# Second graph layer: project both messages before the neighbour sum, and constant products in TensorE's waits

### Which function is being tuned?

```python
def _L1_gnn_ref(x, adj, W, b):
    Din = x.shape[-1]
    Wi, Wj = (W[:, :Din], W[:, Din:])
    mi = jnp.einsum('bkd,od->bko', x, Wi)
    mj = jnp.einsum('bkd,od->bko', x, Wj)
    a = adj.astype(x.dtype)
    deg = a.sum(axis=1)
    out = deg[None, :, None] * (mi + b) + jnp.einsum('ij,bjo->bio', a, mj)
    return out
...
h = jnp.maximum(_layernorm(x, axis=-1), 0.0)
x = x + _L1_gnn_ref(h, adj, L1_gnn_W, L1_gnn_b)
```

### What was edited?

In the second stage h itself is transposed and split. TensorE multiplies it by the second half of the weights, that product is split into a high and a low part, and two fp32r products of 512 columns by the adjacency matrix sum the neighbours, one step later. The product with the first half of the weights goes to its own bank; VectorE multiplies it by the degree as it adds it to x, and adds the neighbours' sum in a second pass. Apart from that, 30 products of constants are put ahead of TensorE's first work, and products of 512 bf16 columns of constants at places in the first two and the last five steps of the third stage; nothing reads their results.

```diff
-        adjT = sb("adjT", [N, N])
+        adjT = sb("adjT", [N, N], F32R)
...
-                hd = sb_1("hd", [N, 2, G, D])
-                hdT_hi, hdT_lo, ahT_hi, ahT_lo = [sb_1(name, [N, 2, KC, G, N], F32R) for name in ("hdT_hi", "hdT_lo", "ahT_hi", "ahT_lo")]
+                hT1_hi, hT1_lo = [sb_1(name, [N, 2, KC, G, N], F32R) for name in ("hT1_hi", "hT1_lo")]
+                mj_hi, mj_lo = [sb_1(name, [N, 2, G, D], F32R) for name in ("mj_hi", "mj_lo")]
...
-                dve.wait_ge(pre[1].h, 1)
-                nc.vector.tensor_scalar(hd[:, 0], h[:, 0], deg[:, :], None, ALU.mult).then_inc(hd_ready, 1)
...
             def step1(at):
-                pre_dve(dve, 1, at)
                 f, g, p = at.group(0)
                 b, gb, pb = at.group(1)
+                d, gd, pd = at.group(2)
+                pre_dve(dve, 1, at)
+                if d:
+                    dve.wait_ge(mi_full, gd + 1)
+                    dve.wait_ge(pre[1].bias, gd + 1)
+                    nc.vector.scalar_tensor_tensor(x_group(gd), bank[4 + pd][:, :].rearrange("p (c d) -> p c d", c=G), deg[:, :], x_group(gd),
+                                                   ALU.mult, ALU.add).then_inc(mi_added, 1)
                 stats_written(dve, 1, at)
                 if f:
-                    for ready, hi, lo, b0 in ((hdT_ready, hdT_hi, hdT_lo, 0), (ahT_ready, ahT_hi, ahT_lo, 2)):
-                        dve.wait_ge(ready[0], g + 1)
-                        nc.vector.tensor_tensor(lo[:, p], bank[b0 + p][:, :].rearrange("p (k c n) -> p k c n", k=KC, c=G),
-                                                hi[:, p].bitcast(FP32), ALU.subtract).then_inc(ready[1], 1)
+                    dve.wait_ge(pre[1].norm, g * 4 + 4)
                 moments_dve(1, at)
-                n, gn, pn = at.group(-1)
-                if n:
-                    dve.wait_ge(pre[1].h, gn + 1)
-                    if positive(gn - 1):
-                        dve.wait_ge(hdT_full, gn - 1)
-                    nc.vector.tensor_scalar(hd[:, pn], h[:, pn], deg[:, :], None, ALU.mult).then_inc(hd_ready, 1)
+                if f:
+                    dve.wait_ge(hT1_high, g + 1)
+                    if positive(g - 1):
+                        dve.wait_ge(mi_full, g - 1)
+                    nc.vector.tensor_tensor(hT1_lo[:, p], bank[p][:, :].rearrange("p (k c n) -> p k c n", k=KC, c=G),
+                                            hT1_hi[:, p].bitcast(FP32), ALU.subtract).then_inc(hT1_low, 1)
+                if d:
+                    dve.wait_ge(amj_full, gd + 1)
+                    dve.wait_ge(mi_added, gd + 1)
+                    nc.vector.tensor_tensor(x_group(gd), bank[6 + pd][:, :].rearrange("p (c d) -> p c d", c=G), x_group(gd),
+                                            ALU.add).then_inc(pre[1].x, 1)
+                if b:
+                    dve.wait_ge(mj_high, gb + 1)
+                    if positive(gb - 1):
+                        dve.wait_ge(amj_full, gb - 1)
+                    nc.vector.tensor_tensor(mj_lo[:, pb], bank[2 + pb][:, :].rearrange("p (c d) -> p c d", c=G),
+                                            mj_hi[:, pb].bitcast(FP32), ALU.subtract).then_inc(mj_low, 1)
                 if isinstance(at.t, int) and 1 <= at.t <= 3:
                     lo, w, hi = ((wf_lo[:, :, DH:2 * DH], wh_f[:, :, :], wf_hi[:, :, DH:2 * DH]), (flat(ffn1_lo), flat(ffn1), flat(ffn1_hi)),
                                  (flat(ffn2_lo), flat(ffn2), flat(ffn2_hi)))[at.t - 1]
                     dve.wait_ge(w_hi, at.t)
                     nc.vector.tensor_tensor(lo, w, hi.bitcast(FP32), ALU.subtract).then_inc(w_lo, 1)
-                if b:
-                    dve.wait_ge(o1_full, gb + 1)
-                    dve.wait_ge(pre[1].bias, gb + 1)
-                    nc.vector.tensor_tensor(x_group(gb), bank[4 + pb][:, :].rearrange("p (c d) -> p c d", c=G), x_group(gb),
-                                            ALU.add).then_inc(pre[1].x, 1)
...
             def step1(at):
                 f, g, p = at.group(0)
-                if f:
-                    act.wait_ge(hdT_full, g + 1)
+                b, gb, pb = at.group(1)
+                if f:
+                    act.wait_ge(hT1_full, g + 1)
                     if positive(g - 1):
-                        act.wait_ge(o1_full, g - 1)
-                    nc.scalar.copy(hdT_hi[:, p], bank[p][:, :].rearrange("p (k c n) -> p k c n", k=KC, c=G)).then_inc(hdT_ready[0], 1)
-                    act.wait_ge(ahT_full, g + 1)
-                    nc.scalar.copy(ahT_hi[:, p], bank[2 + p][:, :].rearrange("p (k c n) -> p k c n", k=KC, c=G)).then_inc(ahT_ready[0], 1)
+                        act.wait_ge(mi_full, g - 1)
+                    nc.scalar.copy(hT1_hi[:, p], bank[p][:, :].rearrange("p (k c n) -> p k c n", k=KC, c=G)).then_inc(hT1_high, 1)
+                if b:
+                    act.wait_ge(mj_full, gb + 1)
+                    if positive(gb - 1):
+                        act.wait_ge(amj_full, gb - 1)
+                    nc.scalar.copy(mj_hi[:, pb], bank[2 + pb][:, :].rearrange("p (c d) -> p c d", c=G)).then_inc(mj_high, 1)
                 n, gn, _ = at.group(-1)
                 if n and positive(gn - 1) or isinstance(gn, int) and NG <= gn < NG + 2:
-                    act.wait_ge(ahT_full, gn - 1)
+                    act.wait_ge(hT1_full, gn - 1)
...
+            pe.wait_ge(pool_setup, 1)
+            for _ in range(30):
+                nc.tensor.matmul(bank[0][:, 0:N], ones_r[:, :], ones_r[:, :], start=True, stop=True)
...
             def step1(at):
                 f, g, p = at.group(0)
                 b, gb, pb = at.group(1)
-                if f:
-                    pe.wait_ge(hd_ready, g + 1)
+                d, gd, pd = at.group(2)
+
+                def message(dst, first):
+                    for c in range(G):
+                        for k in range(KC):
+                            for src, w in ((hT1_hi, w1T_hi), (hT1_hi, w1T_lo), (hT1_lo, w1T_hi)):
+                                last = nc.tensor.matmul(dst[:, c * D:(c + 1) * D], src[:, pb, k, c, :], w[:, first + k, :],
+                                                        start=(k == 0 and src is hT1_hi and w is w1T_hi), stop=(k == KC - 1 and src is hT1_lo))
+                    return last
+
+                if f:
+                    pe.wait_ge(pre[1].h, g + 1)
                     if positive(g - 1):
-                        pe.wait_ge(hdT_ready[1], g - 1)
-                    transpose_group(bank[p], hd[:, p]).then_inc(hdT_full, 1)
-                    if isinstance(g, int) and g == 1:
+                        pe.wait_ge(hT1_low, g - 1)
+                    transpose_group(bank[p], h[:, p]).then_inc(hT1_full, 1)
+                if b:
+                    if isinstance(gb, int) and gb == 0:
                         pe.wait_ge(pre[0].x, NG)
-                    if positive(g - 1):
-                        pe.wait_ge(ahT_ready[1], g - 1)
-                    for k in range(KC):
-                        for c in range(G):
-                            last = nc.tensor.matmul(bank[2 + p][:, (k * G + c) * N:(k * G + c + 1) * N], h[:, p, c, k * N:(k + 1) * N],
-                                                    adjT[:, :], start=True, stop=True)
-                    last.then_inc(ahT_full, 1)
+                    pe.wait_ge(hT1_low, gb + 1)
+                    if positive(gb - 1):
+                        pe.wait_ge(mj_low, gb - 1)
+                    message(bank[2 + pb], KC).then_inc(mj_full, 1)
+                if d:
+                    pe.wait_ge(mj_low, gd + 1)
+                    if positive(gd - 1):
+                        pe.wait_ge(pre[1].x, gd - 1)
+                    for part in (mj_hi, mj_lo):
+                        last = nc.tensor.matmul(bank[6 + pd][:, :], adjT[:, :], part[:, pd].rearrange("p c d -> p (c d)"),
+                                                start=part is mj_hi, stop=part is mj_lo)
+                    last.then_inc(amj_full, 1)
                 if b:
-                    pe.wait_ge(hdT_ready[1], gb + 1)
-                    pe.wait_ge(ahT_ready[1], gb + 1)
                     if positive(gb - 1):
-                        pe.wait_ge(pre[1].x, gb - 1)
-                    for c in range(G):
-                        for k in range(2 * KC):
-                            src_hi, src_lo = (src[:, pb, k % KC, c, :] for src in ((hdT_hi, hdT_lo) if k < KC else (ahT_hi, ahT_lo)))
-                            o = bank[4 + pb][:, c * D:(c + 1) * D]
-                            nc.tensor.matmul(o, src_hi, w1T_hi[:, k, :], start=(k == 0), stop=False)
-                            nc.tensor.matmul(o, src_hi, w1T_lo[:, k, :], start=False, stop=False)
-                            last = nc.tensor.matmul(o, src_lo, w1T_hi[:, k, :], start=False, stop=(k == 2 * KC - 1))
-                    last.then_inc(o1_full, 1)
+                        pe.wait_ge(mi_added, gb - 1)
```

(32 more changed lines are left out.)

### Where does the old version spend its time?

One profiled execution on the slowest core, in us unless ns is written; L12 is line 12 of the kernel. 1 busy time (PEld: TensorE's weight loads), 2 busy tenths in 40 slices (PEclk: granted clock), 3 DMA queues, 4 the chain that ended last, 5 costly groups with the idle time before them and its releaser, 6 DMA issues.

```text
span 1442.6 us, 32369 instructions
## 1 busy us (share of the span) xinstructions
PE 1372.7 (95%) x11669; PEld 1238.8 (86%) x11733; DVE 1133.1 (79%) x2732; ACT 1012.6 (70%) x3245; POOL 357.6 (25%) x684
## 2 busy tenths in 40 slices
PE   7999999999989998899999999999999999999974
PEld 6888888888879997788998889889898888988973
DVE  5788888777758776678888888888888888887764
ACT  5888888888855545667777776777777777777743
POOL 2222222222226663103122221221212212121111
PEclk9999999999989999999999999999999999999997
DMA  7500000000000000000000000000000000000000
GB/s 252 172 2 2 2 2 2 2 2 2 2 1 1 2 1 1 1 2 2 16 8 16 9 8 16 9 16 8 9 16 9 16 8 9 16 9 13 12 15 22
DMA packets 23999, 25.68 MB, mean 18 GB/s; under 512 B 1952, under 2 KB 23200, under 8 KB 23712
## 3 DMA queue, kind: packets, MB, share of 16 engines
q1 hardware_dynamic: 23120, 23.54, 5.1%
q10 hardware_dynamic: 720, 0.07, 0.0%
HBM read 15.21 MB, written 8.39 MB: 16 GB/s over the span
## 4 chain that ended last, share of the span: by engine, by line
PE 78%; ACT 14%; issue 4%; DVE 3%; DMA 0%; POOL 0%; SPq 0%; ACTq 0%; DVEq 0%; POOLq 0%
PE bank L1530 10%; PE bank L1502 7%; PE bank L1328 6%; PE bank L1515 4%; PE bank L1351 4%; PE bank L1429 4%; PE bank L1298 4%; PE bank L1603 3%; PE bank L1562 3%; PE bank L1336 3%; PE bank L1416 2%; PE bank L1407 2%; PE bank L1462 2%; PE bank L1464 2%; PE bank L1463 2%
## 5 line engine op out<-in xcount | busy, mean ns | idle before, releaser
L1003 ACT ACTIVATE probs<-bank,negtop 128x128 f32<-128x128 f32 x512 | 185.6, 413 | 48.6 <-DVE negtop L717 48.6
L1530 PE MATMUL bank<-wout_hi,headsT_hi 128*128 128x258 f32 x512 | 153.8, 300 | 0.0
L1530 PE MATMUL bank<-wout_lo,headsT_hi 128*128 128x258 f32 x512 | 145.1, 283 | 0.0
L1530 PE MATMUL bank<-wout_hi,headsT_lo 128*128 128x258 f32 x512 | 144.9, 283 | 0.0
L309 POOL TENSOR_TENSOR var_eps<-mv,eps_tile 128x2 f32<-128x2 f32 x96 | 35.5, 370 | 432.5 <-DVE mv L295 432.5
L1515 PE MATMUL bank<-probsT,whs 128*128 128x128 f32 x1024 | 138.0, 279 | 0.2 <-ACT probsT L1175 0.2
L1003 ACT ACTIVATION_READ_ACCUMULATOR probs<-bank,negtop 128x1 f32 x512 | 129.1, 252 | 0.0
L1515 PEld LDWEIGHTS bank<-probsT,whs 128*128 128x128 f32 x1024 | 126.0, 194 | 0.9 <-ACT probsT L1175 0.4
L783 DVE TENSOR_TENSOR headsT_lo<-em,headsT_hi 128x512 fp32r<-128x512 f32 x128 | 110.9, 866 | 6.7 <-ACT headsT_hi L1155 5.6
L533 POOL TENSOR_TENSOR var_y<-mv_y,eps_tile 128x2 f32<-128x2 f32 x32 | 6.8, 211 | 436.5 <-DVE mv_y L907 436.5
L325 ACT ACTIVATE h<-x_all,shift,rstd 128x256 f32<-128x256 f32 x192 | 104.9, 597 | 8.1 <-POOL shift L315 8.0
(11 more groups left out here) (250 smaller groups left out, 4559.5 us busy)
## 6 DMA issues: line engine op xcount, KB each, us to landing
x_all<-in_x SPq DMA_DIRECT2D x32, 256.0 KB, 2.8
out_x<-x_all SPq DMA_DIRECT2D x32, 256.0 KB, 2.1
wh<-in_L_gnn_W_heads SPq DMA_DIRECT2D x2, 512.0 KB, 8.7
a_heads<-in_L_gnn_a_heads SPq DMA_DIRECT2D x1, 1024.0 KB, 11.8
wout<-in_L_gnn_W_out SPq DMA_DIRECT2D x1, 1024.0 KB, 11.2
raw<-in_L_gnn_W SPq DMA_DIRECT2D x1, 512.0 KB, 4.2
ffn<-in_L_gnn_w SPq DMA_DIRECT2D x2, 256.0 KB, 6.8
probsT<-in_L_gnn_Wq SPq DMA_DIRECT2D x1, 256.0 KB, 3.8
```

What stands on the lines that cost most here:

```text
L1003: last = nc.scalar.activation(probs[:, r, i, :], bank[4 + r][:, i * N:(i + 1) * N], ACT.Exp, bias=negtop0[:, r, i:i + 1], scale=float(DH) ...
L1530: last = nc.tensor.matmul(bank[5 + c][:, 0:D + 2], src[:, i, o, c, :], w[:, k, :], start=(k == 0 and src is headsT_hi and w is wout_hi), s ...
```

### How fast was the old version?

| | before |
|---|---|
| time, median of 3 | 1442.74 us (1439.64 to 1443.42) |
| profiled execution, its own time | 1444.35 us |
| span of the profiled execution | 1442.6 us |
| mean granted TensorE clock | 0.981 of full |
| TensorE busy (matmuls) | 1372.7 us, 95% |
| VectorE busy | 1133.1 us, 79% |
| ScalarE busy | 1012.6 us, 70% |
| GpSimd busy | 357.6 us, 25% |
| chain that ended last | TensorE 78%, ScalarE 14%, issue 4%, VectorE 3% |

### Faster or slower?

Run time went down by 1.5%.

| | before | after |
|---|---|---|
| time, median of 5 | 1442.89 us (1439.64 to 1443.68) | 1421.41 us (1419.76 to 1423.50) |
| ratio to before | | 0.9854, 95% interval 0.9841 to 0.9868 |
| span of the profiled execution | 1442.6 us | 1421.7 us |
| mean granted TensorE clock | 0.981 | 0.995 |

The kernel became 21.5 us faster, 1.5%. The chain of waits of the kernel after (start us, us, what), in the second stage, shows what answers to the earlier trace rows: the adjacency products (L1484) take 0.46 us instead of 0.89, and a step of the weight products (L1463) starts 3.76 us behind the one before instead of 4.21.

What follows compares the result with a forecast made beforehand. The prediction took TensorE to bound the kernel in the second stage. It summed 13 us there, 3 between the stages and 2 at the end to 18 us, so 1424.5 us, range 1416 to 1434.

Steps and rivals of the forecast that it cites:

- TensorE's saving: Second stage: two 512-column products replace eight of 128 columns; a step falls 0.38 to 0.45 us, say 13 us over 32 groups.
- VectorE stays second: Second stage: VectorE's work goes from 3.25 to 3.45 us a step, still under the step of about 3.8 us.
- the wait for the new sum: Second stage: VectorE's wait for the new sum was said to have a whole step of slack.
- The end: Last 14 us of the kernel, at clock 0.50: 2 us gained after what the added products themselves delay.
- Between the stages: Between the stages: 24 products took 8.62 us against 6.1 at the later pace; constants' products raise the clock, 3 us gained.
- The start: Start of the kernel: the constants' products give perhaps 0.5 us, cancelled by the extra adjacency sum.
- The extra sum at the stage's end: End of the second stage: the extra adjacency sum adds about 0.5 us, cancelling the gain at the start.

### Why was the prediction right, and where its sizes were off?

**The main cause.** The kernel went from 1442.9 to 1421.4 us mainly because TensorE, which was busy for all 40.0 us of a window in the middle of the second stage, got 0.45 us less to do in each of 32 steps: the step fell from 4.21 to 3.75 us, which is 14.4 us in all. With that change alone, and no constants' products, the kernel was 14.1 us faster than before. With the two new adjacency products issued twice, the step went back to 4.22 us and the time rose by 15.3 us. Another 5.5 to 6.5 us come from the constants' products in the last five steps of the third stage: added alone to the kernel before, they made it 5.5 us faster.

**TensorE's saving, predicted as 13 us: right.** The forecast took 0.89 us away and put back at most 0.51, priced from the third stage's products of 512 columns. The two new ones took 0.46 us, so the step fell by 0.45, the upper end of the 0.38 to 0.45 forecast. The forecast called what it removed eight products; the code has four, and each fp32 product stands as two instructions in the profile. The sum went by time and was not touched. Each fp32 product of 128 columns thus took 0.89 / 4 = 0.22 us, as long as one fp32r product of 512 columns, 0.46 / 2 = 0.23; the weight products, fp32r of 256 columns, start 0.12 us apart. So a column in fp32 costs four times a column in fp32r here. The Trainium skill (FP8 and Floating Point Precision, TensorE Precision Notes) gives true fp32 as four passes through the array, and this trace agrees. Both kernels sum over 512 columns a step, at fp32 before and twice at fp32r after, which is where the half comes from. The adjacency matrix holds only zeros and ones by the reference and needs no low part, so two products do where the weights need three.

**VectorE stays second: right, with more room than thought.** Predicted were 3.45 us of work in a step of 3.8. It is 35.31 / 40 x 3.75 = 3.31 us, and 0.43 us of each step VectorE waits for TensorE's neighbour sum. When TensorE got 0.46 us more per step, that wait became 0.89 us, and VectorE held nothing back. One reading of the forecast was wrong here without a price: it gave the wait for the new sum a whole step of slack. TensorE has that slack, since its input is split a step earlier; VectorE has none, since it adds the sum in the same step that TensorE makes it.

**The end, predicted as 2 us: the right mechanism, mis-sized by three.** The last 14 us before ran at half clock, and the forecast looked only at that stretch and subtracted a delay by the constants' products. The stretch from VectorE's last `f_high` (a landmark of the last group, 103 us before the end) to the end of the kernel fell from 103.2 to 96.7 us, in the kernel after and equally when only those products were added to the kernel before. In the last 14 us themselves 2.4 us were won, near the forecast: the last group's first transposes there fell from 1.10 to 0.67 us, its projection from 2.11 to 1.18, its last product from 1.24 to 0.73. The other 4.1 us lay ahead, where the forecast put nothing. About 2.2 of them came from 1379 to 1385 us, behind a wait, with the clock at 0.76 and 0.56 in the windows from 1375 and from 1380 us; 1.6 from 1413 to 1429 us, where the clock was 0.77 from 1409 to 1414 and 0.64 from 1424 to 1429. Of the chain in these places, before and then after:

```profile
1380.13 2.56 PE bank L1603 x12
...
1412.98 2.46 PE bank L1603 x12
...
1430.98 2.11 PE bank L1620 x8
```
```profile
1396.13 1.45 PE bank L1633 x12
...
1412.06 1.18 PE bank L1650 x8
```

L1603 became L1633 and L1620 became L1650; the second row of before is the first of after. And the delay by the constants' products, which the forecast subtracted, does not show: behind each batch of them TensorE still waited 0.21 to 0.93 us for another engine's input.

**Between the stages, predicted as 3 us: nothing came of the products.** From the first to the third group of the third stage the kernel after takes 1.3 us less than before, but the new second stage without any constants' product takes just as little (37.1 us against 37.2). The forecast priced 24 products at half clock (8.62 us against 6.1) and took it that the constants' products raise the clock where it is at half. That step failed here. With them the clock stood at 1.00 from 548 to 558 us, and the first twelve products of the third stage's first projection took 3.1 us instead of 4.4 without them. Then TensorE waited 1.79 us for ScalarE (`whs`), the clock behind that wait was 0.66 from 558 to 563 us, and the other twelve took 4.62 us instead of 3.07. So the half clock was moved from one half of the projection to the other: the first group's stretch became 0.8 us longer and the second's 0.7 us shorter, and nothing was left. What the 1.3 us against the kernel before come from stays open.

**The start, predicted as 0.5 us: no difference shown.** Without the 30 products ahead of the first work the kernel had the ratio 0.9856 to the kernel before, with them 0.9854. They end at 8.2 us while the weights have arrived at 5.8, and so hold back the first transposes by 2.3 us. The low clock that they were to prevent (0.57 from 12 to 16 us in the kernel before) is missing as well in three other executions without them.

**The sum.** 13 + 3 + 2 was 18 us; 14.1 for the stage and 5.5 to 6.5 for the end make 19.6 to 20.6 of the measured 21.5; the rest is within the intervals of these differences, about 2 us each. The end returned 3.5 to 4.5 us more than forecast and the passage between the stages 3 less. That these two misses nearly cancel is luck; only the 13 us for TensorE came true for the reason given. The extra sum at the stage's end, set at 0.5 us against the start, stands in the chain of waits with 0.69 us.

### What carries over to other kernels?

Where the chain consists of one engine's instructions back to back and that engine shows no wait, what is removed from its list is gained in full, as long as the next engine's work still fits in the shorter step; check that with its wait, not with its busy share. A matrix that needs no low part was cheaper here on a split operand, in two fp32r products, than in one fp32 product over the same columns (0.46 against 0.89 us); whether one instruction of 512 columns matters beside four of 128 was not tried. Constants' products paid in a draining pipeline whose TensorE pieces are short and lie between other engines' waits; each place of them needs its own test, since those between the stages and those at the start returned nothing here. Where the clock is low in one trace, look at a second trace before pricing it.

### What did the runs show of the hardware that was not expected?

In the first stage's third step all kernels run the same code, and TensorE waits 1.7 us for VectorE in each. Behind that wait the eight instructions of the output projection took 1.99 us in three executions and about 3.64 us in three others, among them one of the first stage's code of before. In the kernel without the start products the row reads

```profile
60.94 3.64 PE L1443 MATMUL bank<-woT,att0T 128*128 128x256 f32 x8 [1.69 <-DVE att0T L710]
```

and in the trace of the kernel before

```profile
61.40 1.99 PE L1429 MATMUL bank<-woT,att0T 128*128 128x256 f32 x8 [1.69 <-DVE att0T L709]
```

The windows of the kernel after show the granted clock: 1.00 up to 63 us, with TensorE nearly idle from 61, then half.

```profile
62.00:63.00 1.00, 0.05 (x1) 0.06 (x1) 0.97 (x3) 0.00 (x0) 0.00 (x0) 1.00 0.29 100
63.00:64.00 1.00, 1.00 (x3) 0.82 (x4) 0.96 (x3) 0.27 (x2) 0.00 (x0) 0.56 0.42 128
64.00:65.00 1.00, 1.00 (x4) 0.82 (x3) 0.96 (x3) 1.00 (x7) 0.00 (x0) 0.50 0.69 217
```

So the same wait in the same code brings the clock to 1.2 GHz in one execution and leaves it at 2.4 in another, and 1.7 us of a trace's difference can be that alone. The +1.7 us of the first stage is such a sum: 1.6 us from the start, 1.7 us more at this wait, and 1.5 us less in the stage's last step. The Trainium skill (TensorE: Matmul & The Clock Gate, What's actually happening) notes that the number of slow products at a kernel's start differs between runs of one kernel; these six traces show the like at a wait 60 us into the kernel, with three executions at half clock behind it and three at full.
